# A fused decoder block on eight cores: the fourth visit's z projected next to its convolution, its rows and delta straight behind their inputs, and the last sums of the third visit behind the first unit inputs

## The chip, the cores and the metric

The kernel runs on the 8 cores of one Trainium2 chip, one batch element on each, with no exchange between the cores. The metric is the device time of the slowest core in microseconds. Each core has TensorE (PE in the rows; PEld is its weight loading), VectorE (DVE), ScalarE (ACT), GpSimd (POOL) and SyncE (SP), which issues all the DMAs of this kernel.

## What is computed

One decoder block over x of shape (8, 256, 256): two Mamba layers with a residual, cross attention with 16 heads, and a quantised feed-forward block, with a layer norm behind each of the three. The change lies in the second Mamba layer.

```python
def mamba(x, in_w, cw, cb, xp_w, dtp_w, dtp_b, A_log, Dp, out_w):
    xz = jnp.einsum('bld,ed->ble', x, in_w)
    xc, z = jnp.split(xz, 2, axis=-1)
    xp = jnp.pad(xc, ((0, 0), (D_CONV - 1, 0), (0, 0)))
    xc = sum((xp[:, k:k + Ln, :] * cw[:, k] for k in range(D_CONV))) + cb
    xc = jax.nn.silu(xc)
    dbl = jnp.einsum('ble,re->blr', xc, xp_w)
    dt, Bm, Cm = jnp.split(dbl, [DT_RANK, DT_RANK + D_STATE], axis=-1)
    dt = jax.nn.softplus(jnp.einsum('blr,er->ble', dt, dtp_w) + dtp_b)
    A = -jnp.exp(A_log)
    dA = jnp.exp(dt[..., None] * A)
    dBu = (dt * xc)[..., None] * Bm[:, :, None, :]
    # h = dA_t * h + dBu_t ; y = sum over the 16 states of h * C_t
    _, ys = jax.lax.scan(step, h0, (dA, dBu, Cm))
    y = ys + xc * Dp
    y = y * jax.nn.silu(z)
    return jnp.einsum('ble,de->bld', y, out_w)
for i in range(2):
    x = mamba(layernorm(x)) + x
```

## The kernel before

**Tiling.** The sequence of 256 tokens is cut into two tiles of 128. Two layers by two tiles make four visits, numbered 0 to 3; "the third visit" is v = 2, "the fourth" v = 3. A visit first prepares its inputs and then goes through 16 units, s = 0 to 15. A unit is one pair of the 16 states for two of the four chunks of 128 inner channels, so a tile of 128 partitions by 4 x 128 numbers.

**A visit's preparation**, as steps: `project_x`, `copy_x`, `convolve` (TensorE, with diagonal matrices of the taps), `silus` (ScalarE, to xc), `project_rows` (TensorE: the low-rank delta, B and C rows of xc), `copy_rows` (ScalarE, two copies to low_rows), `turn_rows` (TensorE), `b_diagonals` (VectorE), `project_dt` (TensorE), `softplus` (ScalarE, to dt), `scale_x` (VectorE, dt times xc), `turn_dtx` (TensorE), `copy_dtxT` (ScalarE). The second tile of a layer also needs `first_exponents` (GpSimd), `first_decays` (ScalarE) and `carry_over` (GpSimd), which carry the state across the tile's edge. SyncE stores the copied rows in DRAM and loads them back broadcast over all partitions as b_rows and c_rows. `project_z` (TensorE) writes z to the bank y_ps of the visit; `silu_z` (ScalarE) takes its silu, for the last visit from that bank. `silus` begins with a load of the silu table, the last `silu_z` ends with a load of the softplus table, `softplus` with a load of the exponential table.

**A unit's steps**: `unit_decay` (ScalarE, four exponentials, to decay or d_ps), `unit_input` (even units: TensorE, to u_ps; odd units: GpSimd from b_rows, to u_sb, and `add_carry`), `scan` (VectorE, to state), `weigh` (state times c_rows, to one of three buffers called weighted: VectorE for units 9, 11, 13 and 15, GpSimd for the others), `add_unit` (TensorE, four matmuls that add the weighed unit to y_ps; "sum s" below). Then `gate` (VectorE, y times silu of z), `turn_gated`, `copy_gated`, `project_out` and `add_out` finish the visit.

**What sets the order.** Each engine runs its instructions in the order of one table, `ORDER`, of 716 steps; every engine's part of the program goes through the whole table and issues the steps that are its own. SyncE follows a program of its own. Semaphores tie the engines together. Two waits matter here. A weighing may start only when the sum that used its buffer before is added, and TensorE's unit input needs the scan three units before:

```python
after(pool, y_added, g - RING + 1)          # weigh, GpSimd; VectorE has the same; RING = 3
after(pe, scanned, UNITS_N * v + s - 3)     # unit_input
ve.wait_ge(y_added, UNITS_N * (v + 1))      # gate
sp.wait_ge(rows_ready, v + 1)               # SyncE's store of the copied rows
```

Here g is 16 v + s, and y_added counts added sums. The line numbers in the rows are those of the kernel before; L1122 and L1123 are the two copies of `copy_rows`, L1114 `silu_z`, L1116 the softplus table load, L1101 `silus`, L1128 `softplus`, L1142 `copy_dtxT`, L1162 `unit_decay`, L1169 `copy_gated`, L708 `project_z`, L733 `project_dt`, L797 `add_unit`, L812 `turn_gated`, L825 `project_out`, L1326 `scan`, L1339 and L1721 the weighings on VectorE and GpSimd, L1355 `gate`, L1360 `add_out`, L1673 `first_exponents`, L1697 GpSimd's unit input.

Of the kernel before, what the change touches and what calls it, by code (L numbers as in the profile page):

```python
# [151 lines left out]
    ("weigh", 2, 11), ("silu_z", 2), ("turn_rows", 3), ("add_unit", 2, 10), ("silu_z", 3), ("add_unit", 2, 11),
    ("weigh", 2, 13), ("project_dt", 3), ("weigh", 2, 14), ("b_diagonals", 3), ("add_unit", 2, 12),
    ("add_unit", 2, 13), ("softplus", 3), ("scale_x", 3), ("first_exponents", 3), ("weigh", 2, 15), ("turn_dtx", 3),
    ("first_decays", 3), ("add_unit", 2, 14), ("copy_dtxT", 3), ("carry_over", 3, 0), ("add_unit", 2, 15),
    ("offset_x", 0), ("unit_decay", 3, 0), ("unit_input", 3, 0), ("gate", 2), ("unit_input", 3, 1),
    ("unit_decay", 3, 1), ("unit_input", 3, 2), ("scan", 3, 0), ("add_carry", 3, 1), ("unit_decay", 3, 2),
    ("unit_input", 3, 3), ("turn_gated", 2), ("scan", 3, 1), ("copy_gated", 2), ("add_carry", 3, 3),
    ("carry_over", 3, 1), ("unit_decay", 3, 3), ("scan", 3, 2), ("unit_input", 3, 5), ("project_out", 2),
    ("unit_decay", 3, 4), ("scan", 3, 3), ("weigh", 3, 0), ("unit_decay", 3, 5), ("unit_input", 3, 4), ("add_out", 2),  # L160
    ("weigh", 3, 1), ("statistics_f", 0), ("unit_decay", 3, 6), ("skip", 3), ("norm_f", 0), ("root_f", 0),
# [1662 lines left out]
```

How the kernel before makes its waits and increments, by code:

```python
    def after(eng, semaphore, count):  # L498
        if count > 0:
            eng.wait_ge(semaphore, count)
# [53 lines left out]
    def wait_copied(i):  # L554
        if i > 0:
            nc.tensor.wait_ge(pT_copied, i - by_dve(i))
        if by_dve(i):
            nc.tensor.wait_ge(dve_pT_copied, by_dve(i))
# [18 lines left out]
        @block.sync  # L578
# [14 lines left out]
                sp.dma_start(w[k].rearrange("p (k h) -> p k h", k=(KD, KH)[k]),  # L593
                             d[half].rearrange("(k p) h -> p k h", p=P)).then_inc(ffn_loaded[k], 16)
            sp.dma_start(skip_diag[0][:, :, :], d["skip_diag"][0]).then_inc(skip_diag_loaded[0], 16)
            sp.dma_start(ctxT, d["ctxT"]).then_inc(ctx_wk_loaded, 16)
            for k, tile_of, loaded in ((1, wk, ctx_wk_loaded), (2, wv, wv_loaded)):
                sp.dma_start(tile_of, d["wa"][k].rearrange("(k p) c -> p k c", p=P)).then_inc(loaded, 16)
            sp.dma_start(mask.rearrange("p (t l) -> p t l", t=TILES),
                         d["mask"].rearrange("(t p) c -> p t c", p=P)).then_inc(mask_loaded, 16)
            for v in range(VISITS):
                sp.wait_ge(rows_ready, v + 1)
                sp.dma_start(d["bc_rows"][v], low_rows[XB:XR, :]).then_inc(rows_stored, 16)
                sp.wait_ge(rows_stored, 16 * v + 16)
                after(sp, own_input_ready, UNITS_N // 2 * (v - 1))
# [4 lines left out]
                if v == 1:  # L611
                    sp.wait_ge(v_ps_ready, 1)
                    sp.wait_ge(off_ready, 1)
```

## Time and profile before

| | |
|---|---|
| three runs | 225.99, 228.79, 236.38 us; median 228.79 |
| profiled execution | 225.65 us |
| span of its slowest core, core 7 | 223.9 us, mean granted TensorE clock 0.987 |
| spans of the other cores | 220.4 to 223.6 us |
| busy share of that span | TensorE 86%, VectorE 76%, ScalarE 69%, GpSimd 57% |
| chain that ended last, by engine | TensorE 45%, ScalarE 27%, VectorE 11%, GpSimd 9% |

The span reaches from the first to the last instruction of a core; the execution's time has 1.75 us more around it. A row of the timeline gives the start, the duration, the engine, the line, the operation, what is written from what, and in brackets the idle time ahead of it with what ended it. Rows that follow each other closely are merged, with their count behind an x. The stretch that the change touches lies between 117 and 136 us of core 7's span.

### The profile page before, as it was taken

How to read it: one execution, taken by the hardware profiler on the slowest of the kernel's cores; microseconds unless marked ns; L12 is line 12 of the kernel's file. 1: busy time of each engine (PE TensorE's matmuls, PEld its weight loads, DVE VectorE, ACT ScalarE, POOL GpSimd, SP SyncE). 2: the span in 40 equal slices, each digit the busy share in tenths (PEclk: the TensorE clock that was granted, in tenths of full speed). 3: DMA queues.
4: the chain of work that ended last, by engine and by line, in shares of the span. 5: the costliest groups of instructions: out<-in, count | busy, mean ns of one | idle time of the engine just before them, and what ended most of it. 6: DMA issues, size and time to landing. Idle time of an engine off the chain costs nothing.

```text
span 223.9 us, 3884 instructions; the slowest of 8 cores (220.4 to 223.9 us)
## 1 busy us (share of the span) xinstructions
PE 193.0 (86%) x1300; PEld 145.4 (65%) x1300; DVE 169.5 (76%) x264; ACT 153.6 (69%) x449; POOL 128.6 (57%) x152
## 2 busy tenths in 40 slices
PE   2999978688879998999999989799999999887780
PEld 0685778646657887777996777677667646545540
DVE  1106869999799858999899568998947298778855
ACT  2375757899927897997798897299665259941500
POOL 6900044889889998979999579989821200000002
PEclk9999999999999999999999999799999999999997
DMA  5996399929000000620000390000000000000001
GB/s 82 292 307 201 78 250 268 323 69 403 1 0 3 0 0 7 173 108 0 3 0 0 72 346 14 0 0 3 0 0 3 0 0 4 1 3 0 0 0 47
DMA packets 7463, 17.14 MB, mean 77 GB/s; under 512 B 866, under 2 KB 4850, under 8 KB 6804
## 3 DMA queue, kind: packets, MB, share of 16 engines
q1 hardware_dynamic: 7444, 16.91, 24.8%
q8 instruction: 10, 0.16, 0.3%
q14 instruction: 9, 0.07, 0.1%
HBM read 16.58 MB, written 0.33 MB: 75 GB/s over the span
## 4 chain that ended last, share of the span: by engine, by line
PE 45%; ACT 27%; DVE 11%; POOL 9%; issue 7%; POOLq 0%; DVEq 0%; ACTq 0%
ACT d_ps L1162 7%; ACT decay L1162 6%; POOL weighted L1721 6%; PE y_ps L797 5%; PE y_ps L651 4%; PE u_ps L776 3%; ACT c_rows L1208 3%; DVE state L1326 3%; PE y_ps L708 2%; PE bank L890 2%; PE bank L902 2%; PE y_ps L916 2%; PE bank L733 2%; ACT L1098 2%; PE bank L825 2%
## 5 line engine op out<-in xcount | busy, mean ns | idle before, releaser
L1721 POOL TENSOR_TENSOR weighted<-state,c_rows 128x512 f32<-128x512 f32 x48 | 61.8, 1303 | 7.0 <-PE y_ps L797 5.1
L1697 POOL TENSOR_TENSOR u_sb<-dtx,b_rows 128x512 f32<-128x512 f32 x32 | 43.5, 1367 | 26.0 <-DMA b_rows<-bc_rows_dram 20.2
L1162 ACT ACTIVATE decay<-dt,negA 128x127 f32<-128x127 f32 x128 | 40.6, 390 | 2.3 <-DVE state L1326 2.3
L1326 DVE TENSOR_TENSOR_SCAN state<-d_ps,u_sb 128x512 f32<-128x512 f32 x32 | 38.7, 1208 | 4.4 <-POOL u_sb L1709 2.3
L1326 DVE TENSOR_TENSOR_SCAN state<-decay,u_ps 128x512 f32<-128x512 f32 x32 | 38.6, 1206 | 3.8 <-PE u_ps L783 1.5
L1162 ACT ACTIVATE d_ps<-dt,negA 128x127 f32<-128x127 f32 x128 | 39.4, 354 | 2.7 <-DVE state L1326 2.7
L797 PE MATMUL y_ps<-ident,weighted 128*128 128x128 f32 x256 | 36.9, 281 | 3.4 <-POOL weighted L1721 2.7
L797 PEld LDWEIGHTS y_ps<-ident,weighted 128*128 128x128 f32 x256 | 29.9, 145 | 9.3 <-POOL weighted L1721 5.8
L776 PE MATMUL u_ps<-b_diag,dtxT 128*128 128x256 f32 x128 | 33.1, 386 | 2.7 <-DVE state L1326 1.9
L1735 POOL TENSOR_TENSOR ln_rstd<-ln_var,minus_half 128x1 f32<-128x1 f32 x8 | 4.9, 606 | 52.3 <-DVE ln_var L1403 52.3
L776 PEld LDWEIGHTS u_ps<-b_diag,dtxT 128*128 128x128 f32 x128 | 22.6, 190 | 6.7 <-DVE state L1326 2.2
L1339 DVE TENSOR_TENSOR weighted<-state,c_rows 128x512 f32<-128x512 f32 x16 | 16.9, 1054 | 4.7 <-PE y_ps L797 3.7
L651 PE MATMUL y_ps<-zero_b 128*128 128x512 bf16 x41 | 13.5, 442 | 4.4 <-POOLq L1650 4.4
L690 PE MATMUL bank<-conv_in,conv_diag 128*128 128x128 f32 x128 | 15.0, 275 | 0.3 <-ACT conv_in L1092 0.3
L690 PEld LDWEIGHTS bank<-conv_in,conv_diag 128*128 128x128 f32 x128 | 14.7, 192 | 0.5 <-issue 0.5
L1208 ACT ACTIVATE c_rows<-bank,negmax 128x256 f32<-128x256 f32 x20 | 9.2, 476 | 4.2 <-DVE negmax L1449 4.1
L1298 DVE TENSOR_TENSOR b_diag<-ident,bank 128x1024 f32<-128x1024 f32 x4 | 4.8, 1209 | 9.3 <-PE bank L726 9.3
L651 PE MATMUL u_ps<-zero_b 128*128 128x512 bf16 x34 | 9.7, 380 | 1.1 <-DVE amax L1497 1.1
L651 PEld LDWEIGHTS y_ps<-zero_b 128*128 128x128 bf16 x41 | 4.2, 109 | 8.2 <-POOLq L1650 4.4
L676 PEld LDWEIGHTS bank<-hT,w_in 128*128 128x128 f32 x64 | 8.1, 200 | 1.4 <-issue 1.0
L676 PE MATMUL bank<-hT,w_in 128*128 128x128 f32 x64 | 8.4, 283 | 0.4 <-ACT hT L1085 0.4
L1449 DVE TENSOR_REDUCE negmax<-bank 128x2 f32<-128x512 f32 x10 | 6.4, 677 | 3.0 <-PE bank L893 3.0
(237 smaller groups left out, 351.6 us busy)
## 6 DMA issues: line engine op xcount, KB each, us to landing
c_rows<-bc_rows_dram SPq DMA_DIRECT2D x4, 1024.0 KB, 9.2
state<-in_ffn_w SPq DMA_DIRECT2D x2, 1024.0 KB, 12.8
b_rows<-bc_rows_dram SPq DMA_DIRECT2D x4, 512.0 KB, 6.0
w_mix<-in_w_mix SPq DMA_DIRECT2D x2, 674.0 KB
w_out<-in_w_out SPq DMA_DIRECT2D x2, 512.0 KB, 14.7
...
```

The costliest lines, as they stand in the source:

```text
L651: pe.matmul(free[:, :], zero_b[:, :], four, start=True, stop=True)
L676: mm = pe.matmul(half_bank(half)[:, e % 2 * W:(e % 2 + 1) * W], w_in[layer(v)][:, k * E + e * P:k * E + (e + 1) * P], hT[:, k, :], start=( ...
L690: mm = pe.matmul(half_bank(half)[:, e % 2 * W:(e % 2 + 1) * W], conv_diag[:, e * CONV + c, :], conv_in[layer(v)][:, e, tile(v) * W + c:til ...
L776: mm = pe.matmul(u_ps[g % 2][:, e * 2 * W:(e + 1) * 2 * W], dtxT[v % 2][:, (chunk(s) + e) * P:(chunk(s) + e + 1) * P], b_diag[v % 2][:, 2 ...
L797: mm = pe.matmul(y_ps[v % 2][:, (chunk(s) + e) * P:(chunk(s) + e + 1) * P], weighted[g % RING][:, e, n, :], ident[:, :], start=False, stop ...
L1162: a = nc.scalar.activation((decay if on_pe(s) else d_ps)[g // 2 % DECAYS][:, e, n, 1:], dt[v % 2][:, chunk(s) + e, 1:], ACT.Exp, scale=neg ...
L1208: a = nc.scalar.activation(probs[i % AHEAD][:, h, :], pair_bank(t, u)[:, h * L:(h + 1) * L], ACT.Exp, bias=negmax[i % AHEAD][:, h:h + 1], ...
L1326: nc.vector.tensor_tensor_scan(state[:, slot(s), :, :].rearrange("p c l -> p (c l)"), (decay if on_pe(s) else d_ps)[g // 2 % DECAYS][:, :, ...
L1339: nc.vector.tensor_tensor(weighted[g % RING][:, :, :, :], state[:, slot(s), :, :].rearrange("p (e n) l -> p e n l", e=2), c_rows[v % 2][:, ...
L1449: nc.vector.tensor_reduce(negmax[i % AHEAD][:, :], pair_bank(t, u)[:, :].rearrange("p (h l) -> p h l", h=2), AX.X, ALU.max, negate=True).t ...
L1697: nc.gpsimd.tensor_tensor(u_sb[g % 2][:, :, :, :], dtx[v % 2][:, chunk(s):chunk(s) + 2, :].unsqueeze(2).to_broadcast([P, 2, 2, W]), b_rows ...
L1721: nc.gpsimd.tensor_tensor(weighted[g % RING][:, :, :, :], state[:, slot(s), :, :].rearrange("p (e n) l -> p e n l", e=2), c_rows[v % 2][:, ...
```

## The change

Only the table changes, between the twelfth scan of the third visit and the third unit input of the fourth; every step is still there, and the tail of the table behind this place is the same. The core of the diff, with the lines that hold the steps that the text speaks of:

```diff
-    ("scan", 2, 12), ("unit_decay", 2, 14), ("convolve", 3, 1), ("weigh", 2, 7), ("scan", 2, 13),
-    ("unit_decay", 2, 15), ("weigh", 2, 8), ("silus", 3), ("add_unit", 2, 6), ("unit_input", 2, 14), ("weigh", 2, 9),
...
+    ("scan", 2, 12), ("unit_decay", 2, 14), ("convolve", 3, 1), ("project_z", 3), ("unit_input", 2, 14),
+    ("unit_input", 2, 15), ("add_unit", 2, 6), ("add_unit", 2, 7), ("unit_decay", 2, 15), ("silus", 3), ("silu_z", 2),
```

Since each engine takes only its own steps, what changes is read best from each engine's instructions. The lines of the kernel after are one lower than those of before.

ScalarE, from the silus of the fourth visit's convolution (xc1) to its exponential table load. zs0 and zs1 are the silus of z of the third and fourth visit, low_rows the two copies of the rows, dt1 the softplus. Before:

```order
L1101 ACTIVATE xc1<-bank1,w_mix1 128x128 x2
L1122 ACTIVATE low_rows<-bank0 16x128
L1123 ACTIVATE low_rows<-bank0 32x128
L1114 ACTIVATE zs0<-zs0 128x512
L1114 ACTIVATE zs1<-y_ps1 128x512
L1116 ACT_TABLE_LOAD
L1128 ACTIVATE dt1<-bank1 128x512
L1130 ACT_TABLE_LOAD
```

After:

```order
L1100 ACTIVATE xc1<-bank1,w_mix1 128x128 x2
L1113 ACTIVATE zs0<-zs0 128x512
L1113 ACTIVATE zs1<-y_ps1 128x512
L1115 ACT_TABLE_LOAD
L1121 ACTIVATE low_rows<-bank0 16x128
L1122 ACTIVATE low_rows<-bank0 32x128
L1127 ACTIVATE dt1<-bank1 128x512
L1129 ACT_TABLE_LOAD
```

The two copies of the rows moved from ahead of both silus of z and the table load to behind them.

TensorE, from the fourth visit's convolution on. Rows from weighted are sums of the third visit (the first in each list is sum 6), y_ps1 from w_mix1 and hT is z, bank0 from xc1 the row projection, bank0 from low_rows the turned rows, bank1 from dtw1 delta, and u_ps1 the input of unit 14. Before:

```order
L797 MATMUL y_ps0<-ident,weighted2 128x128 x4
L776 MATMUL u_ps1<-b_diag0,dtxT0 128x256 x2
L797 MATMUL y_ps0<-ident,weighted0 128x128 x4
L797 MATMUL y_ps0<-ident,weighted1 128x128 x4
L797 MATMUL y_ps0<-ident,weighted2 128x128 x4
L717 MATMUL bank0<-xc1,w_mix1 64x128 x4
L708 MATMUL y_ps1<-w_mix1,hT 128x512 x2
L726 MATMUL bank0<-ident,low_rows 128x16
L797 MATMUL y_ps0<-ident,weighted0 128x128 x4
L797 MATMUL y_ps0<-ident,weighted1 128x128 x4
L733 MATMUL bank1<-low_rows,dtw1 128x128 x4
L797 MATMUL y_ps0<-ident,weighted2 128x128 x4
```

After:

```order
L707 MATMUL y_ps1<-w_mix1,hT 128x512 x2
L775 MATMUL u_ps1<-b_diag0,dtxT0 128x256 x2
L796 MATMUL y_ps0<-ident,weighted2 128x128 x4
L796 MATMUL y_ps0<-ident,weighted0 128x128 x4
L716 MATMUL bank0<-xc1,w_mix1 64x128 x4
L796 MATMUL y_ps0<-ident,weighted1 128x128 x4
L725 MATMUL bank0<-ident,low_rows 128x16
L732 MATMUL bank1<-low_rows,dtw1 128x128 x4
L796 MATMUL y_ps0<-ident,weighted2 128x128 x4
L796 MATMUL y_ps0<-ident,weighted0 128x128 x4
L796 MATMUL y_ps0<-ident,weighted1 128x128 x4
L796 MATMUL y_ps0<-ident,weighted2 128x128 x4
```

z went to the front; sum 9 went from ahead of the row projection to behind delta, and sums 10 and 11 from ahead of delta to behind it. Further on, sums 14 and 15 went from ahead of the fourth visit's first unit input to behind it.

VectorE, from the last scan of the third visit (d_ps1) to the first scan of the fourth (decay0, u_ps0). weighted1, 0 and 2 are the weighings of units 11, 13 and 15. Before:

```order
L1326 SCALAR_TENSOR_TENSOR state<-d_ps1,u_sb1 128x512
L1339 TENSOR_TENSOR weighted1<-state,c_rows0 128x512
L1339 TENSOR_TENSOR weighted0<-state,c_rows0 128x512
L1298 TENSOR_TENSOR b_diag1<-ident,bank0 128x1024
L1306 TENSOR_TENSOR dtx1<-dt1,xc1 128x512
L1339 TENSOR_TENSOR weighted2<-state,c_rows0 128x512
L1355 TENSOR_TENSOR gated<-y_ps0,zs0 128x512
L1326 SCALAR_TENSOR_TENSOR state<-decay0,u_ps0 128x512
```

After:

```order
L1325 SCALAR_TENSOR_TENSOR state<-d_ps1,u_sb1 128x512
L1338 TENSOR_TENSOR weighted1<-state,c_rows0 128x512
L1297 TENSOR_TENSOR b_diag1<-ident,bank0 128x1024
L1305 TENSOR_TENSOR dtx1<-dt1,xc1 128x512
L1338 TENSOR_TENSOR weighted0<-state,c_rows0 128x512
L1338 TENSOR_TENSOR weighted2<-state,c_rows0 128x512
L1325 SCALAR_TENSOR_TENSOR state<-decay0,u_ps0 128x512
L1354 TENSOR_TENSOR gated<-y_ps0,zs0 128x512
```

The weighing of unit 13 went behind the diagonals and the scaling of x, and the gate behind the first scan. On GpSimd only one instruction moves: the input of unit 15 goes from behind the weighings of units 7 and 8 to ahead of them. SyncE's program is as it was.

## Rows read from the trace of the kernel before

**Rows 1.** Spans and granted clock of the cores: the slowest core.

```profile
core 7: 223.9 us, clock 0.987
```

**Rows 2.** Chain of waits: start, us, what; z's projection.

```profile
121.96 1.91 PE y_ps L708 x4
```

**Rows 3.** Timeline of ScalarE, core 7: third and fourth visit's preparation, and later waits.

```profile
86.14 1.28 ACT L1116 ACT_TABLE_LOAD   x1
87.43 0.27 ACT L1122 ACTIVATE low_rows<-bank 16x128 f32<-16x128 f32 x1
...
120.13 1.15 ACT L1101 ACTIVATE xc<-bank,w_mix 128x128 f32<-128x128 f32 x4
...
122.35 0.27 ACT L1123 ACTIVATE low_rows<-bank 32x128 f32<-32x128 f32 x1
122.65 0.63 ACT L1114 ACTIVATE zs<-zs 128x512 f32<-128x512 f32 x1
123.91 0.60 ACT L1114 ACTIVATE zs<-y_ps 128x512 f32<-128x512 f32 x1 [0.64 <-PE y_ps L708]
...
126.18 0.60 ACT L1128 ACTIVATE dt<-bank 128x512 f32<-128x512 f32 x1 [0.37 <-PE bank L733]
...
128.32 0.60 ACT L1142 ACTIVATE dtxT<-bank 128x512 f32<-128x512 f32 x1
...
132.32 0.57 ACT L1169 ACTIVATE gT<-bank 128x512 f32<-128x512 f32 x1
...
141.04 1.28 ACT L1162 ACTIVATE decay<-dt,negA 128x127 f32<-128x127 f32 x4 [2.33 <-DVE state L1326]
```

**Rows 4.** Timeline of TensorE, core 7, from 117 to 134 us.

```profile
117.43 0.60 PE L797 MATMUL y_ps<-ident,weighted 128*128 128x128 f32 x4
...
124.99 1.15 PE L733 MATMUL bank<-low_rows,dtw 17*128 17x128 f32 x8
...
131.17 0.64 PE L812 MATMUL bank<-ident,gated 128*128 128x128 f32 x4
...
133.04 1.97 PE L825 MATMUL bank<-w_out,gT 128*128 128x256 f32 x8 [0.81 <-ACT gT L1169]
```

**Rows 5.** Timeline of VectorE, core 7, from 118 to 136 us.

```profile
118.12 1.81 DVE L1339 TENSOR_TENSOR weighted<-state,c_rows 128x512 f32<-128x512 f32 x1 [0.17 <-issue]
...
129.19 0.69 DVE L1355 TENSOR_TENSOR gated<-y_ps,zs 128x512 f32<-128x512 f32 x1 [0.98 <-PE y_ps L797]
...
130.31 1.22 DVE L1326 TENSOR_TENSOR_SCAN state<-decay,u_ps 128x512 f32<-128x512 f32 x1 [0.43 <-PE u_ps L783]
...
132.43 1.22 DVE L1326 TENSOR_TENSOR_SCAN state<-d_ps,u_sb 128x512 f32<-128x512 f32 x1 [0.89 <-ACT decay L1162]
...
135.79 0.40 DVE L1360 TENSOR_TENSOR xm<-bank,xm 128x256 f32<-128x256 f32 x1
```

**Rows 6.** Timeline of GpSimd and SyncE's queue, core 7, 115 to 131 us.

```profile
115.65 3.73 POOL L1721 TENSOR_TENSOR weighted<-state,c_rows 128x512 f32<-128x512 f32 x3
...
124.08 0.32 SPq L607 DMA_DIRECT2D b_rows<-bc_rows_dram  x1
...
126.93 0.74 POOL L1673 TENSOR_TENSOR first_decay<-negA,dt 128x64 f32<-128x64 f32 x1 [0.44 <-ACT dt L1128]
...
130.72 1.28 POOL L1697 TENSOR_TENSOR u_sb<-dtx,b_rows 128x512 f32<-128x512 f32 x1 [1.37 <-DMA b_rows<-bc_rows_dram]
```

**Rows 7.** Timeline of GpSimd on core 0: the same multiplication.

```profile
127.49 1.28 POOL L1697 TENSOR_TENSOR u_sb<-dtx,b_rows 128x512 f32<-128x512 f32 x1
```

**Rows 8.** Windows of 1 us, core 7: PE, PEld, DVE, ACT, POOL busy, PEclk, DMA.

```profile
140.00:141.00 1.00, 0.00 (x0) 0.00 (x0) 1.00 (x2) 0.00 (x0) 1.00 (x3) 1.00 0.00 0
...
142.00:143.00 1.00, 0.65 (x6) 0.57 (x6) 0.96 (x3) 0.32 (x2) 1.00 (x4) 0.92 0.00 0
...
144.00:145.00 1.00, 1.00 (x7) 1.00 (x6) 1.00 (x2) 0.00 (x0) 0.92 (x2) 0.50 0.00 0
...
146.00:147.00 1.00, 1.00 (x7) 0.52 (x6) 1.00 (x2) 1.00 (x5) 0.26 (x1) 0.87 0.00 0
```

More of the change, by code:

```diff
@@ L152 @@
[L152 to L161, printed above, removed]
@@ new lines @@
+    ("turn_dtx", 3), ("first_decays", 3), ("copy_dtxT", 3), ("add_unit", 2, 13), ("weigh", 2, 7), ("scan", 2, 13),
+    ("weigh", 2, 8), ("weigh", 2, 9), ("scan", 2, 14), ("weigh", 2, 10), ("scan", 2, 15), ("weigh", 2, 12),
+    ("weigh", 2, 11), ("weigh", 2, 14), ("b_diagonals", 3), ("scale_x", 3), ("first_exponents", 3), ("weigh", 2, 13),
+    ("weigh", 2, 15), ("carry_over", 3, 0), ("offset_x", 0), ("unit_decay", 3, 0), ("unit_input", 3, 0),
+    ("unit_decay", 3, 1), ("unit_input", 3, 1), ("add_unit", 2, 14), ("add_unit", 2, 15), ("scan", 3, 0), ("gate", 2),
@@ new lines @@
+    ("scores", 0, 0), ("scan", 3, 8), ("unit_decay", 3, 10), ("unit_input", 3, 11), ("maximum", 0, 0),
+    ("add_unit", 3, 4), ("unit_decay", 3, 11), ("unit_input", 3, 10), ("add_carry", 3, 9), ("maximum", 0, 1),
+    ("weigh", 3, 5), ("exps", 0, 0), ("scan", 3, 9), ("unit_input", 3, 12), ("exps", 0, 1), ("add_carry", 3, 11),
+    ("weigh", 3, 6), ("scan", 3, 10), ("unit_decay", 3, 12), ("turn_probs", 0, 0), ("turn_probs", 0, 1),
+    ("weigh", 3, 7), ("scan", 3, 11), ("add_unit", 3, 5), ("copy_probs", 0, 0), ("add_unit", 3, 6),
@@ new lines @@
+    ("unit_decay", 3, 15), ("weigh", 3, 11), ("add_carry", 3, 15), ("scores", 0, 2), ("weigh", 3, 12),
+    ("weigh", 3, 13), ("offset_x", 1), ("add_unit", 3, 11), ("scan", 3, 15), ("add_unit", 3, 12), ("weigh", 3, 14),
+    ("weigh_values", 0, 0), ("maximum", 0, 4), ("maximum", 0, 5), ("add_bias", 0), ("exps", 0, 4),
+    ("add_unit", 3, 13), ("weigh", 3, 15), ("add_unit", 3, 14), ("exps", 0, 5), ("turn_probs", 0, 4),
+    ("add_unit", 3, 15), ("copy_probs", 0, 4), ("turn_probs", 0, 5), ("gate", 3), ("copy_probs", 0, 5),
@@ L219 @@
+    ("add_carry", 3, 6), ("add_carry", 3, 8), ("add_carry", 3, 10), ("add_carry", 3, 12), ("add_carry", 3, 14),
 ]
```

111 lines of the change are left out of this document (52 added, 59 removed).

## The prediction

> **What bounds the kernel now.** I read the granted clock and span of each core, then the chain of waits of the slowest core, then that core's engines row by row from 117 to 142 us. Core 7 is the slowest: its span is 223.9 us [rows 1], inside an execution of 225.65 us, so 1.75 us lie around the span. Times below are on core 7's span clock.
>
> In the stretch that the table rewrites, the chain runs through the preparation of the fourth visit. TensorE projects the rows, then z for 1.91 us [rows 2], then turns the rows and adds weighted sums. ScalarE waits for none of that for long: it copies the rows until 122.62, does the two silus of z (0.63 and 0.60 us), loads the softplus table, and waits 0.37 us for delta [rows 3]. VectorE gates the third visit at 129.19, scans the first unit at 130.31 after 0.43 us of waiting for its input, and the second at 132.43 after another 0.89 us [rows 5]. That second scan is the row to watch. Its input is made by GpSimd, which sat idle 1.37 us until the broadcast of the B rows had landed at 130.72; the broadcast was issued at 124.08, after the store of the rows that ScalarE copies [rows 6]. So two strings set the fourth visit's start on this core: copied rows, store, broadcast, GpSimd input, second scan; and delta, exponents, transposed inputs, first scan. They end within 2 us of each other, and both must move for a gain.
>
> **The change part by part.**
>
> *z ahead of the rows on TensorE.* The 1.91 us of z [rows 2] move from behind the row projection to right behind the convolution. There they fill time in which the silus, which end at 120.13 + 1.15 = 121.28 [rows 3], are not ready anyway. The fourteenth unit's input and the add of sum 6 move behind it: the add stood at 117.43 [rows 4] and comes at about 117.4 + 1.9 + 0.9 = 120.2. VectorE's weighing of unit 9 waits for that add through the ring of three buffers; it started at 118.12 [rows 5] and starts at about 120.9. The scans of units 14 and 15 are queued behind it and come 1.7 to 2.4 us later, ending near 124.2. Nothing of the fourth visit's scans hangs on them: delta is not ready before 125.8. Cost 0 on the path, with that as cover.
>
> *Both silus of z, and the table load, ahead of the copies of the rows on ScalarE.* This is the term that decides. From 121.28 come 0.63 + 0.60 + 1.28 us with some 0.02 us between each, to 123.86, and then two copies of 0.27 us, to 124.42. Before, the second copy ended at 122.35 + 0.27 = 122.62 [rows 3]. The copied rows are 1.80 us later. The third visit already runs in this order, and there the first copy starts at 87.43, where the load from 86.14 ends: the copy does wait out the load [rows 3]. The store, the broadcast's issue and its landing are paced from the copy and SyncE has nothing else queued, so the B rows are there at 130.72 + 1.80 = 132.52. GpSimd multiplies for 1.28 us [rows 6] and adds the carry; the second scan, 1.71 us behind 130.72 before, starts at 134.23 instead of 132.43: **+1.80 us**.
>
> The Trainium skill, page "ScalarE: Activation LUTs", section "What ACT_TABLE_LOAD costs", puts a switch of tables at about 2.66 us, a load of 1.28 and a drain of 1.38. The trace agrees with the load and not with the drain, since the copy begins as the load ends. By the page the term would be 3.2 us; the sum goes by the row.
>
> *Rows and delta straight behind their inputs.* The rows are turned at about 124.5 and delta is projected at about 124.65 for 1.15 us [rows 4], to 125.80. The softplus starts at 125.85, where it started at 126.18: 0.33 us earlier, and its table is already there. This is the whole of what the string of delta can win at its head.
>
> *The last sums of the third visit behind it.* Sums 9 to 12 now stand on TensorE behind delta's projection. GpSimd's weighing 12 may start only when sum 9 is added (three buffers again), so at about 126.4, add 9 following delta's projection at once and taking 0.60 us like the add of 117.43 [rows 4]; before, it stood behind no such wait. Weighings 12 and 14 take 3.73 / 3 = 1.24 us each [rows 6], to 128.9. The first exponents stand behind them: they started at 126.93 and took 0.74 us [rows 6], and now end near 129.65. Then ScalarE's exponential of them and the copy of the transposed inputs end at about 130.5, against 128.32 + 0.60 = 128.92: 1.6 us later. TensorE's first unit input needs that copy, and the first scan, which stood at 130.31 [rows 5], 1.39 us behind its end, comes at 131.9. I bound this string by -0.3 (the adds and weighings do not hold it) and +2.4 us (each weighing also loses what the one slow weighing of 1.81 us lost on VectorE [rows 5], split over two); 1.6 is the sum of rows.
>
> *Gate behind the first scan, sums 14 and 15 behind the first unit input.* TensorE adds them at 131.9 to 132.8, the first scan ends at 133.1, and the gate of 0.69 us fits before 134.23, with 0.4 us to spare. It costs nothing there, covered by the wait for the B rows; without that cover it would cost its 0.69. But the gated tile is turned at 133.9 where it was turned at 131.17 [rows 4]. That takes 0.64 us, so ScalarE copies it from 134.6 to 135.15 against 132.32 [rows 3], and the decay of the fourth unit, queued behind that copy, ends near 136.35. The fourth scan could start at 134.23 + 2.25 = 136.48, so the decay just makes it. The output projection, 1.97 us [rows 4], ends at 137.3, and VectorE's add of the output follows the fourth scan: it stood at 135.79 [rows 5], 3.36 us behind the second scan, and comes at 137.59.
>
> *After that.* From the add of the output on, VectorE walks through normalisations one behind the other, and the others wait for it: ScalarE sat 2.33 us at 141.04 [rows 3]. That slack swallows what TensorE and ScalarE lose beyond VectorE's 1.80, and gives nothing back of the 1.80 itself. The rest of the program is in unchanged order.
>
> **Sum.** 225.65 + 1.80 = 227.45 us for the profiled execution, 0.8% slower. The runs of before were 225.99, 228.79 and 236.38; the median of 228.79 lies 3.1 us over the profiled time. The mean of the profiled and the two lower runs is 226.8, and with 1.8 it gives **228.6 us**, which I take as the time. About 2% is what a measurement of this kernel can tell from no change, so the likeliest verdict is no difference.
>
> **Rivals.**
>
> *The clock falls in the new hole (the slower side).* TensorE has nothing between sum 8 (to about 122.6) and the turned rows (124.5), and again about 1.2 us before the first unit input. Before, TensorE was 0.00 busy from 140 to 141, and within five windows, from 142 (0.92 granted) to 147 (0.87), the granted clock fell to 0.50, which is 1.2 of 2.4 GHz, and came back: (0.08 + 0.13) x 2 us at the ends and three windows at 0.50 between them make about 3.4 us [rows 8]. The new hole of 1.9 us is no shorter than that idle microsecond. TensorE's work in such a stretch takes twice as long, so one costs at most 3.4 / 2 = 1.7 us, and here it would lie on delta, the adds and the first inputs. One gives 228.6 + 1.7 = 230.3. It decides for "slower by over 2%" from the point where two such stretches fall on the path: 1.8 + 3.4 = 5.2 us, 232.0. For it speaks the row of before; against it, that the matrix engine is busy between the two holes. The Trainium skill, page "TensorE: Matmul & The Clock Gate", section "HAM oscillation — how this bites in real kernels", says that each wait long enough re-throttles the engine, which is this rival.
>
> *The strings do not bind as I read them (no change, or a gain).* On core 0 GpSimd began the same multiplication at 127.49 with no idle time before it [rows 7], so the B rows are not always late. If they come with time to spare, and the weighings keep clear of the exponents, only the 0.33 us of delta remains: 225.3 on the profiled time, 226.5 on mine. Against it: the weighings' wait is in the order of instructions, and gives 1.6 us without any DMA. A gain over 2% would need 4.5 us, more than all of VectorE's idle time in these rows.
>
> *The change only shuffles slack.* If the later walk of VectorE has hidden slack, or the clock no longer falls at 143, up to 1.7 of the 1.8 comes back: 226.9.
>
> **How the numbers follow.** Forecast, +1.0 to +2.6 us: 0.55, of which 0.02 beyond 2% by the spread of the runs. Clock: 0.25, of which 0.16 beyond 2%. No binding: 0.08, of which 0.02 a gain over 2%. Slack: 0.07. The rest, 0.05, I do not see: 0.03 a gain over 2%, 0.02 a loss over 2%. So faster by over 2% 0.02 + 0.03 = 0.05, slower 0.02 + 0.16 + 0.02 = 0.20, within 2% 0.75. The range reaches from the profiled time's end of the "no binding" case, 225.3, to two clock stretches with 0.4 us of spread, 232.4.
>
> **What would show it.** Right: the softplus table load directly behind the two silus and the copies of the rows some 1.8 us later against the silus of x; GpSimd waiting for sum 9 before weighing 12; the second scan of the fourth visit 1.8 us later while the gate stands before it; the same distance from there to the end. Wrong: no idle time of GpSimd before weighing 12, B rows landing early, or a clock of 0.50 between 124 and 134.

## The result, and the profile after

The changed kernel is slower by 1.1%: the ratio to the kernel before is **1.0112, interval 1.0081 to 1.0143**, less than the 2% from which it would count as slower. The median over 20 runs is 234.47 us (227.48 to 240.26), against 227.05 us for 20 runs of before (225.25 to 239.27). Ten of the 20 runs of after, those of 238.85 us and more, had two cores at a mean granted clock near 0.86, as cores 6 and 7 of the profiled execution had (0.873 and 0.864), and eight of before lie as high (236.38 and more), so the 234.47 mixes two populations, and the ratio is taken from the others (227.48 to 230.08 for after).

The cores of the profiled execution of after (239.16 us), in answer to [rows 1]; only cores 0 to 5 are read here:

```profile
core 2: 225.2 us, clock 0.973
...
core 4: 226.4 us, clock 0.969
...
core 6: 237.3 us, clock 0.873
```

Cores reach the fourth visit at different times, so all events are compared from one mark on the same core, the start of ScalarE's silus of the convolution ("the mark"; 120.13 on core 7 of before, 118.17 on core 3 of after). Times behind the mark, in us:

| | before, all cores | after, core 3 |
|---|---|---|
| second copy of the rows ends | 2.49 | 4.02 |
| softplus of delta starts | 6.05 | 5.27 |
| weighing 14 ends | 6.35 | 9.39 |
| first exponents start | 6.79 | 9.36 |
| first scan starts | 10.18 | 12.26 |
| second scan starts | 11.3 on four cores, 12.3 to 12.8 on the four that wait for B rows | 13.98 |
| add of the output starts | 15.16, and 15.66 to 16.18 | 17.87 |

ScalarE on core 3 of after, in answer to [rows 3]:

```profile
119.19 0.65 ACT L1113 ACTIVATE zs<-zs 128x512 f32<-128x512 f32 x1
...
120.34 1.28 ACT L1115 ACT_TABLE_LOAD   x1
121.63 0.27 ACT L1121 ACTIVATE low_rows<-bank 16x128 f32<-16x128 f32 x1
121.92 0.27 ACT L1122 ACTIVATE low_rows<-bank 32x128 f32<-32x128 f32 x1
123.44 0.60 ACT L1127 ACTIVATE dt<-bank 128x512 f32<-128x512 f32 x1 [1.25 <-PE bank L732]
...
128.30 0.26 ACT L1146 ACTIVATE first_decay<-first_decay 128x64 f32<-128x64 f32 x1 [2.96 <-POOL first_decay L1672]
128.46 0.58 ACT L1141 ACTIVATE dtxT<-bank 128x512 f32<-128x512 f32 x1
```

The copies stand behind silus and load, as planned. Then ScalarE is idle for 2.96 us, waiting for GpSimd's exponents of delta. TensorE on the same core, in answer to [rows 2, 4]; the first row is z:

```profile
115.50 1.88 PE L707 MATMUL y_ps<-w_mix,hT 128*128 128x512 f32 x4
...
122.25 0.23 PE L725 MATMUL bank<-ident,low_rows 16*128 16x16 f32 x1 [1.52 <-ACT low_rows L1122]
122.25 1.15 PE L732 MATMUL bank<-low_rows,dtw 17*128 17x128 f32 x8
123.33 3.72 PE L796 MATMUL y_ps<-ident,weighted 128*128 128x128 f32 x16
...
129.09 1.13 PE L775 MATMUL u_ps<-b_diag,dtxT 128*128 128x256 f32 x4 [1.13 <-ACT dtxT L1141]
```

z takes the same time as before, in its new place. The 16 matmuls at 123.33 are sums 9 to 12, four each; sum 9 is what GpSimd waits for. GpSimd, in answer to [rows 6]:

```profile
124.33 3.23 POOL L1720 TENSOR_TENSOR weighted<-state,c_rows 128x512 f32<-128x512 f32 x2 [3.72 <-PE y_ps L796]
127.53 0.74 POOL L1672 TENSOR_TENSOR first_decay<-negA,dt 128x64 f32<-128x64 f32 x1
...
129.50 1.27 POOL L1696 TENSOR_TENSOR u_sb<-dtx,b_rows 128x512 f32<-128x512 f32 x1
```

The last row is the one that waited 1.37 us for the B rows before [rows 6]. It has no wait now, though its rows were requested 1.5 us later: GpSimd itself is late. Of cores 0 to 5 only cores 1 and 4 still wait there to speak of, 1.25 and 0.33 us. VectorE, in answer to [rows 5]:

```profile
125.14 1.30 DVE L1338 TENSOR_TENSOR weighted<-state,c_rows 128x512 f32<-128x512 f32 x1 [0.38 <-PE y_ps L796]
127.09 1.02 DVE L1338 TENSOR_TENSOR weighted<-state,c_rows 128x512 f32<-128x512 f32 x1 [0.66 <-PE y_ps L796]
130.43 1.22 DVE L1325 TENSOR_TENSOR_SCAN state<-decay,u_ps 128x512 f32<-128x512 f32 x1 [2.32 <-PE u_ps L782]
131.57 0.67 DVE L1354 TENSOR_TENSOR gated<-y_ps,zs 128x512 f32<-128x512 f32 x1
132.15 1.21 DVE L1325 TENSOR_TENSOR_SCAN state<-d_ps,u_sb 128x512 f32<-128x512 f32 x1
...
134.90 1.22 DVE L1325 TENSOR_TENSOR_SCAN state<-d_ps,u_sb 128x512 f32<-128x512 f32 x1 [0.42 <-ACT d_ps L1161]
136.04 0.40 DVE L1359 TENSOR_TENSOR xm<-bank,xm 128x256 f32<-128x256 f32 x1
```

VectorE is idle for 2.32 us, then scans, gates, and scans again without a pause: the gate stands in the open. The wait for the decay, 0.42 us, was there before too (0.39 on core 0). The windows of core 3, in answer to [rows 8] (PE, PEld, DVE, ACT, POOL busy, granted clock, DMA share and GB/s):

```profile
121.00:122.00 1.00, 0.00 (x0) 0.00 (x0) 1.00 (x2) 0.96 (x3) 0.00 (x0) 1.00 0.00 0
...
123.00:124.00 1.00, 1.00 (x8) 0.88 (x7) 0.80 (x1) 0.56 (x1) 0.00 (x0) 0.80 0.07 16
124.00:125.00 1.00, 1.00 (x7) 1.00 (x6) 0.69 (x1) 0.98 (x2) 0.67 (x1) 0.50 0.30 115
...
127.00:128.00 1.00, 0.97 (x9) 0.73 (x7) 0.91 (x1) 0.00 (x0) 1.00 (x2) 1.00 0.96 389
```

Behind the new hole the granted clock falls to 0.50, 1.2 GHz. It did so on all of cores 0 to 5 but core 4, for about 3 us, on core 2 for nearly 7.

**Where the time is, in one sum.** The slowest of cores 0 to 5 of after is core 4 (226.4 us), the slowest of before core 7 (223.9). Core 4 reaches the mark at 120.45 instead of 120.13 (+0.32), the add of the output 17.87 behind it instead of 15.66 (+2.21), the fourth visit's gate 28.35 behind that instead of 29.39 (-1.04), and the end 59.73 behind the gate instead of 58.75 (+0.98, beside a fall of the clock at 205 to 209 us that core 7 had not). Together +2.47 us, 1.1% of 225.65. The last term comes from code that the change did not touch, and a single pair of cores can't tell how much of the ratio it makes. The -1.04 is real too: cores of before that wait for B rows lose 0.5 to 1.0 us more behind the add of the output, among it one VectorE operation of a norm that takes 0.98 on core 7 instead of 0.48 us, while the cores without that wait need 28.34.

### The profile page after: what moved, and what is told of

Same layout as the page of the kernel before. It is cut to its first block, busy times and chain, and to the rows that moved or that the text cites. A ratio compares the mean times of both kernels' runs of the same rounds, so it can differ in the third digit from the quotient of the medians.

```text
span 237.4 us, 3884 instructions; the slowest of 8 cores (222.9 to 237.4 us)
## 1 busy us (share of the span) xinstructions
PE 215.1 (91%) x1300; PEld 163.3 (69%) x1300; DVE 169.0 (71%) x264; ACT 153.5 (65%) x449; POOL 129.2 (54%) x152
## 4 chain that ended last, share of the span: by engine, by line
PE 28%; POOL 7%; DVE 6%; ACT 5%; issue 5%; POOLq 0%; DVEq 0%; ACTq 0%
POOL weighted L1720 4%; PE y_ps L796 4%; PE u_ps L775 3%; ACT c_rows L1207 3%; POOL u_sb L1696 3%; PE bank L889 2%; PE y_ps L915 2%; PE bank L901 2%; PE d_ps L992 1%; PE bank L892 1%; PE y_ps L650 1%; PE bank L824 1%; PE bank L650 1%; PE u_ps L824 1%; PE y_ps L949 1%
## 5 line engine op out<-in xcount | busy, mean ns | idle before, releaser
L1720 POOL TENSOR_TENSOR weighted<-state,c_rows 128x512 f32<-128x512 f32 x48 | 61.8, 1301 | 17.4 <-PE y_ps L796 14.8
L796 PE MATMUL y_ps<-ident,weighted 128*128 128x128 f32 x256 | 41.6, 309 | 2.0 <-POOL weighted L1720 1.1
L775 PE MATMUL u_ps<-b_diag,dtxT 128*128 128x256 f32 x128 | 40.2, 452 | 0.3 <-ACT dtxT L1141 0.2
L796 PEld LDWEIGHTS y_ps<-ident,weighted 128*128 128x128 f32 x256 | 34.5, 159 | 7.8 <-issue 2.2
L775 PEld LDWEIGHTS u_ps<-b_diag,dtxT 128*128 128x128 f32 x128 | 27.4, 228 | 6.6 <-issue 2.1
L1338 DVE TENSOR_TENSOR weighted<-state,c_rows 128x512 f32<-128x512 f32 x16 | 16.0, 1004 | 8.9 <-PE y_ps L796 8.1
L650 PE MATMUL y_ps<-zero_b 128*128 128x512 bf16 x41 | 14.5, 468 | 4.4 <-POOLq L1649 4.4
L689 PE MATMUL bank<-conv_in,conv_diag 128*128 128x128 f32 x128 | 17.1, 299 | 0.0
L689 PEld LDWEIGHTS bank<-conv_in,conv_diag 128*128 128x128 f32 x128 | 16.8, 215 | 0.1
L675 PEld LDWEIGHTS bank<-hT,w_in 128*128 128x128 f32 x64 | 8.7, 213 | 1.3 <-issue 0.8
L675 PE MATMUL bank<-hT,w_in 128*128 128x128 f32 x64 | 9.0, 297 | 0.2 <-ACT hT L1084 0.2
```

The costliest lines, as they stand in the source:

```text
L650: pe.matmul(free[:, :], zero_b[:, :], four, start=True, stop=True)
L675: mm = pe.matmul(half_bank(half)[:, e % 2 * W:(e % 2 + 1) * W], w_in[layer(v)][:, k * E + e * P:k * E + (e + 1) * P], hT[:, k, :], start=( ...
L689: mm = pe.matmul(half_bank(half)[:, e % 2 * W:(e % 2 + 1) * W], conv_diag[:, e * CONV + c, :], conv_in[layer(v)][:, e, tile(v) * W + c:til ...
L775: mm = pe.matmul(u_ps[g % 2][:, e * 2 * W:(e + 1) * 2 * W], dtxT[v % 2][:, (chunk(s) + e) * P:(chunk(s) + e + 1) * P], b_diag[v % 2][:, 2 ...
L796: mm = pe.matmul(y_ps[v % 2][:, (chunk(s) + e) * P:(chunk(s) + e + 1) * P], weighted[g % RING][:, e, n, :], ident[:, :], start=False, stop ...
L1338: nc.vector.tensor_tensor(weighted[g % RING][:, :, :, :], state[:, slot(s), :, :].rearrange("p (e n) l -> p e n l", e=2), c_rows[v % 2][:, ...
```

## The experiments

Each was timed in 5 rounds beside the kernel before. "Add of the output" is always measured from the mark.

**Copies of the rows ahead of both silus of z.** One part of the change undone:

```diff
-    ("silus", 3), ("silu_z", 2), ("project_rows", 3), ("silu_z", 3), ("copy_rows", 3),
+    ("silus", 3), ("project_rows", 3), ("copy_rows", 3), ("silu_z", 2), ("silu_z", 3),
```

> The changed kernel with one part undone: ScalarE copies the rows ahead of both silus of z and the softplus table load, as before the change; TensorE, VectorE and GpSimd stay in the changed order. The changed kernel stands at a ratio of 1.011 to the kernel before, some 2.5 us. Theory A (the B rows, copied 1.8 us later, set the start of the fourth visit): the 1.8 us come back and the ratio falls to about 1.003. Theory B (the sums behind delta hold the weighings of units 12 and 14, these the first exponents): the copies come 1.8 us earlier, so delta's projection and sums 9 to 11 behind it do too, TensorE's hole ahead of the turned rows is gone, the clock stays at 1.00, and the exponents no longer wait for weighings: all of it comes back, ratio 0.998 to 1.001. Both fall if the ratio stays above 1.008.

Ratio **1.0014, 0.9991 to 1.0038**. ScalarE on core 0:

```profile
121.58 0.27 ACT L1122 ACTIVATE low_rows<-bank 16x128 f32<-16x128 f32 x1 [0.95 <-PE bank L717]
121.87 0.27 ACT L1123 ACTIVATE low_rows<-bank 32x128 f32<-32x128 f32 x1
```

The copies end 2.65 behind the mark, and the first scan starts at 10.36 instead of 12.26 (at 11.4 on two cores whose clock fell at 127 to 128 us). The cores add the output at 15.97 to 17.24. Almost the whole loss went with this one exchange. But it moves both strings at once: the B rows are requested 1.4 us earlier, and the turned rows, delta, sum 9 and the weighings behind it all come earlier too. It can't tell which of the two had been paid for.

**Sums 9 and 10 ahead of the turned rows, 11 ahead of delta.** The weighings' string is relieved, the copies stay late:

```diff
-    ("add_unit", 2, 8), ("turn_rows", 3), ("project_dt", 3), ("add_unit", 2, 9), ("add_unit", 2, 10),
-    ("softplus", 3), ("add_unit", 2, 11),
+    ("add_unit", 2, 8), ("add_unit", 2, 9), ("add_unit", 2, 10), ("turn_rows", 3), ("add_unit", 2, 11),
+    ("project_dt", 3), ("softplus", 3),
```

> The changed kernel with another part undone: sums 9 and 10 stand ahead of the turned rows and sum 11 ahead of delta's projection; the copies of the rows stay behind the table load, 1.8 us late. This one separates the two theories. Theory A (the late B rows decide): nothing to speak of comes back, the second scan of the fourth visit stays where it is, ratio 1.007 to 1.011. Theory B (the sums decide, through weighing 12, weighing 14 and the first exponents): GpSimd weighs unit 12 in the hole, the exponents are ready 1.2 to 1.6 us earlier, the hole of TensorE is partly filled so that the clock falls on fewer cores, and the ratio is 1.002 to 1.005; on cores where the B rows then come last, GpSimd shows idle time that ends with their DMA.

Ratio **1.0067, 1.0044 to 1.0090**. Weighing 14 ends at 6.96 instead of 9.39 and the exponents start at 7.47 instead of 9.36, but the first scan still starts at 11.9 to 12.4. TensorE on core 0 shows why:

```profile
126.41 0.63 PE L746 MATMUL bank<-ident,dtx 128*128 128x128 f32 x4 [0.92 <-DVE dtx L1305]
127.02 1.08 PE L796 MATMUL y_ps<-ident,weighted 128*128 128x128 f32 x4
127.90 1.92 PE L775 MATMUL u_ps<-b_diag,dtxT 128*128 128x256 f32 x4
```

The four matmuls of the first unit input take 1.92 us where they took 1.13 in after: the clock was at 0.50 here on all eight cores. The new place of the sums has a price too: delta now stands behind sum 11, which waits for VectorE's weighing, and the softplus starts at 6.74 instead of 5.27. The ratio lies between the two theories' ranges and decides nothing; the run with both cures below follows from it.

**z alone, in the kernel before.** `project_z` of the fourth visit right behind the convolution, the rest of the table as before:

```diff
-    ("convolve", 3, 1), ("weigh", 2, 7),
+    ("convolve", 3, 1), ("project_z", 3), ("weigh", 2, 7),
...
-    ("scan", 2, 15), ("project_z", 3), ("copy_rows", 3),
+    ("scan", 2, 15), ("copy_rows", 3),
```

> The kernel before with one part of the change alone: z of the fourth visit is projected right behind its convolution; all else in the order of before. Both theories: delta is no longer projected behind z, ScalarE need not wait 0.64 us for z between its two silus, and the softplus starts up to 0.9 us earlier; on cores where the B rows come early the first scan follows by 0.5 to 0.9 us, ratio 0.996 to 0.998. Rival: the add of sum 6 behind z delays VectorE's weighing of unit 9 and with it the scans of units 14 and 15 by 2 us, the diagonals of B start no earlier, and GpSimd's weighings 10 to 14 come later: ratio 1.000 to 1.003.

Ratio **1.0033, 1.0012 to 1.0054**. The move alone is a small loss. ScalarE on core 3:

```profile
122.75 0.27 ACT L1121 ACTIVATE low_rows<-bank 16x128 f32<-16x128 f32 x1 [1.80 <-PE bank L716]
```

Unit inputs and sums that stood ahead of the row projection are now queued behind z, the projection comes later, and the copies end at 3.51 instead of 2.49. The softplus stays at 6.10, the B rows come later: GpSimd waits 2.1 to 3.1 us for them on four cores, and their add of the output goes to 16.4 to 17.4. The ratio is close to the rival's range, the reason is not the rival's: weighing 14 ends no later than before (6.24 against 6.35). The prediction's "Cost 0 on the path" for z's move therefore does not hold by itself; in the changed order the copies wait for the table load, and on core 3 the row projection ends at 120.15, ahead of the first copy at 121.63.

**Zero matmuls in the new hole.** After, with 5 matmuls of zeros into the free bank ahead of the turned rows:

```diff
             def turn_rows(v):
 
+                if v == VISITS - 1:
+                    keep_clock(bank[1], 5)
```

> The changed kernel with five matmuls of zeros of 0.27 us each in TensorE's hole ahead of the turned rows of the fourth visit, into a bank that nobody needs then; they change no result. In the changed kernel the granted clock falls to 0.50 at 123 to 127 us on five of six undisturbed cores, right behind that hole. If that fall costs time: the clock stays at 1.00 there, sums 9 to 12 take 0.45 us each again instead of about 0.9, the exponents come 0.3 to 1.0 us earlier, ratio 1.006 to 1.010 against 1.011. If the fall is harmless, because GpSimd's weighings pace the sums anyway: 1.011 as it was.

Ratio **1.0050, 1.0027 to 1.0073**. TensorE on core 3:

```profile
121.06 1.24 PE L650 MATMUL bank<-zero_b 128*128 128x512 bf16 x5
...
123.83 1.53 PE L798 MATMUL y_ps<-ident,weighted 128*128 128x128 f32 x12
```

Three sums in 1.53 us, where core 3 of after needed 3.72 for four, the fourth waiting for weighing 12. No core falls between 100 and 200 us. And yet the end of weighing 14, the first scan (12.26) and the add of the output (17.87) stand where core 3 of after had them. Weighing 12 starts at 5.90 instead of 6.16, but the two weighings then take 3.49 instead of 3.23 us, beside VectorE's scaling of x and its two weighings, and end at 9.39 all the same. On core 3 the fall had cost nothing. It had cost cores 1 and 2 0.3 and 0.5 us (18.17 and 18.38).

**Both together.** After, with the sums early as above, 2 zero matmuls ahead of the turned rows and 3 ahead of the transposed inputs:

```diff
+                if v == VISITS - 1:
+                    keep_clock(bank[1], 2)
...
+                if v == VISITS - 1:
+                    add_zeros(y_ps[0], 3)
```

> The changed kernel with two cures at once: sums 9 and 10 ahead of the turned rows and sum 11 ahead of delta (so that the weighings 12 and 14 do not push the exponents of delta late), and zero matmuls on TensorE in its two holes (2 ahead of the turned rows, 3 of about 0.27 us each ahead of the transposed inputs) so that the granted clock stays at 1.00. Theory A (the weighings' string and the clock, together, are the whole loss): delta's softplus about 6.5 us behind the silus of x, first scan at 10.6 to 11.0, second at 12.2 to 12.6, add of the output near 16.4; ratio to before 1.001 to 1.004, below the 1.0050 of the kernel with only zeros and the 1.0067 of the one with only the sums. Rival B (the late copies and B rows hold the second scan): first scan early but GpSimd idle over 1.5 us ahead of its input on most cores, second scan not before 13.0, ratio 1.005 to 1.007 again.

Ratio **1.0064, 1.0042 to 1.0086**: the rival's. VectorE and, in the last row, GpSimd on core 7, the slowest:

```profile
130.85 1.22 DVE L1329 TENSOR_TENSOR_SCAN state<-decay,u_ps 128x512 f32<-128x512 f32 x1 [1.50 <-PE u_ps L786]
...
134.34 1.22 DVE L1329 TENSOR_TENSOR_SCAN state<-d_ps,u_sb 128x512 f32<-128x512 f32 x1 [1.69 <-issue]
...
137.71 0.40 DVE L1363 TENSOR_TENSOR xm<-bank,xm 128x256 f32<-128x256 f32 x1
...
132.64 1.27 POOL L1700 TENSOR_TENSOR u_sb<-dtx,b_rows 128x512 f32<-128x512 f32 x1 [2.52 <-DMA b_rows<-bc_rows_dram]
```

The first scan did come at 10.85, as theory A said, but GpSimd sat idle 2.52 us for its B rows, and the second scan came at 14.34 behind the mark. Five of the eight cores wait so, 1.4 to 2.5 us; on four of them the B rows set the second scan, and they add the output at 17.1 to 17.7. On three cores (one of the five among them) the clock fell all the same, at 125 to 129 us; their first scan comes at 11.8 to 12.0 and their add of the output at 17.4 to 17.6. Core 2 alone has neither: second scan at 12.57, add of the output at 16.46. So with the weighings out of the way two things hold the cores back here, the late B rows and the clock, about equally.

**Gate and sums 14 and 15 back to their old places**, with the 5 zero matmuls:

```diff
-    ("unit_input", 3, 0), ("unit_decay", 3, 1), ("unit_input", 3, 1), ("add_unit", 2, 14),
-    ("add_unit", 2, 15), ("scan", 3, 0), ("gate", 2),
+    ("add_unit", 2, 14), ("add_unit", 2, 15), ("unit_input", 3, 0), ("unit_decay", 3, 1),
+    ("unit_input", 3, 1), ("gate", 2), ("scan", 3, 0),
```

> The changed kernel with 5 zero matmuls ahead of the turned rows (clock kept, 1.0050 by itself) and, beside that, sums 14 and 15 ahead of the first unit input and the gate ahead of the first scan, as in the kernel before. Theory A (the gate behind the first scan costs its own 0.57 us between the first and second scan, and the late turned gated tile another 0.4 us at the fourth scan, but gate ahead costs the wait for sum 15): the fourth scan without a wait for the decay, the add of the output 0.3 to 1.0 us earlier against the silus than 17.87; ratio 1.001 to 1.004. Rival B (the gate's place only trades: the two sums delay the first unit input by 1.2 us and the gate stands 0.7 us ahead of the first scan): first scan at 13.0 to 13.6 instead of 12.26, add of the output at 17.6 to 18.4, ratio 1.004 to 1.008.

Ratio **1.0076, 1.0048 to 1.0104**. VectorE on core 0:

```profile
128.89 0.69 DVE L1356 TENSOR_TENSOR gated<-y_ps,zs 128x512 f32<-128x512 f32 x1 [0.75 <-PE y_ps L798]
130.47 1.22 DVE L1327 TENSOR_TENSOR_SCAN state<-decay,u_ps 128x512 f32<-128x512 f32 x1 [0.89 <-PE u_ps L784]
131.61 1.20 DVE L1327 TENSOR_TENSOR_SCAN state<-d_ps,u_sb 128x512 f32<-128x512 f32 x1
...
135.45 0.40 DVE L1361 TENSOR_TENSOR xm<-bank,xm 128x256 f32<-128x256 f32 x1
```

The gate fits into VectorE's wait, the first scan stays at 12.26, and the add of the output comes at 17.24 instead of 17.87. So by the rows the place of the gate and of sums 14 and 15 costs 0.63 us. The ratio shows none of it: four cores now wait 0.5 to 1.2 us for the B rows, and two of them, whose clock fell at 144 us, take 29.6 and 29.7 instead of 28.35 us from the add of the output to the fourth gate. The theory's event came, its ratio did not.

**The copies ahead, with zeros in two holes.** The first experiment's kernel with 4 zero matmuls ahead of the transposed inputs and 4 ahead of the ninth unit's input:

```diff
+                if (v, s) == (VISITS - 1, 8):
+                    add_zeros(y_ps[1], 4)
```

> The kernel with the copies of the rows ahead of both silus of z (1.0014 by itself, clock fallen on four cores) plus 4 zero matmuls in each of the two holes behind which its clock fell: ahead of the transposed inputs and ahead of the ninth unit's input of the fourth visit. If the falls of the clock are what is left of its loss: no window below 1.00 from 100 to 200 us, ratio 0.996 to 1.000. If they are not, or the zeros stand in the way of the first unit inputs: 1.001 to 1.003.

Ratio **0.9982, 0.9957 to 1.0007**. No core falls between 100 and 200 us, and all eight add the output at 15.96 to 16.02. The ratio is in the range expected for the clock as the rest of this order's loss, but its interval still holds 1.

**The kernel before, with zeros ahead of the ninth unit's input**, the same edit alone:

> The kernel before with 4 zero matmuls, of about 0.27 us each, ahead of the ninth unit's input of the fourth visit, in the idle 1.57 us of TensorE behind which its own clock fell on two cores. If that fall costs the slowest core what its rows show (29.4 instead of 28.3 us from the add of the output to the fourth gate): ratio 0.995 to 0.998. If the walk of VectorE hides it: 0.999 to 1.001.

Ratio **0.9958, 0.9932 to 0.9984**: the one version here that computes everything and is faster than both kernels. TensorE on core 6:

```profile
138.84 1.02 PE L656 MATMUL y_ps<-zero_b 128*128 128x512 bf16 x4
140.58 1.13 PE L778 MATMUL u_ps<-b_diag,dtxT 128*128 128x256 f32 x4 [0.72 <-DVE state L1328]
```

The idle 1.57 us is now 0.72 and no core falls from 100 to 200 us. The ratio is as expected, the reason only in part. Cores that wait for B rows still take 28.8 to 29.6 us from the add of the output to the fourth gate, so most of what I had put down to the clock there belongs to those late cores.

**Without the fourth visit's B rows.** Three kernels whose GpSimd inputs of the fourth visit use the third visit's B rows, so that nothing waits for the broadcast. They leave the fourth visit's own B rows out of the result, and their times only serve to price that wait:

```diff
+                if v == VISITS - 1:
+                    after(sp, own_input_ready, UNITS_N // 2 * (v - 1) + 1)
+                    sp.dma_start(b_rows[v % 2][:, :, :],
+                                 d["bc_rows"][v - 1][HALF_N:N].unsqueeze(0).to_broadcast([P, HALF_N, W])).then_inc(b_rows_loaded, 16)
                 sp.wait_ge(rows_ready, v + 1)
...
```

First, after with the 5 zero matmuls:

> The changed kernel with 5 zero matmuls ahead of the turned rows (clock kept, 1.0050 by itself), and the B rows of the fourth visit out of play: GpSimd's inputs of that visit use the third visit's B rows, loaded long before, so this part of the output is left out of the computation; the store of the rows and the C rows stay as they are. Prediction's reading (the second scan waits for the B rows, 1.54 us late): the add of the output comes well before 17.87 us behind the silus of x, and the ratio falls below 1.003. Rival (the weighings' string decides, the B rows land before it): add of the output at 17.87 on every core, ratio 1.004 to 1.006.

Ratio **1.0082, 1.0052 to 1.0112**, and on all eight cores the same times as with the rows: first scan 12.26, add of the output 17.87. Taking the suspect away altogether gains nothing. Second, the sums early, with zeros, of which two more stand behind the turned rows than in the run with both cures (2, 2 and 3 instead of 2 and 3):

> The changed kernel with sums 9 and 10 ahead of the turned rows and 11 ahead of delta, zero matmuls for the clock (2 ahead of the turned rows, 2 behind them, 3 ahead of the transposed inputs), and the B rows of the fourth visit taken from the third as in the run beside it (that part is left out of the computation). If the two strings together are the loss: first scan 10.85, second 12.57, add of the output 16.46 on all cores whose clock stays up, none bound by a DMA; ratio 1.000 to 1.003 against 1.0064 with the B rows in play. If something else holds this order back: 1.005 or more.

Ratio **0.9996, 0.9977 to 1.0015**, against 1.0064 with the B rows in play. VectorE on core 7:

```profile
129.85 1.22 DVE L1336 TENSOR_TENSOR_SCAN state<-decay,u_ps 128x512 f32<-128x512 f32 x1 [1.49 <-PE u_ps L793]
...
131.57 1.21 DVE L1336 TENSOR_TENSOR_SCAN state<-d_ps,u_sb 128x512 f32<-128x512 f32 x1
...
135.46 0.40 DVE L1370 TENSOR_TENSOR xm<-bank,xm 128x256 f32<-128x256 f32 x1
```

The add of the output is at 16.46 on all cores, from 17.87. No core's clock falls between 100 and 200 us, so against the 1.0064 two things are gone, the B rows' wait and the fall on three cores. The clean pair is this run and the one before it: both have no B rows to wait for and no fall, they differ in the place of sums 9 to 11 (and in the zeros), and 1.41 us and a ratio of 1.0082 against 0.9996 lie between them. Third, the kernel before with 4 zero matmuls:

> The kernel before with 4 zero matmuls ahead of the ninth unit's input of the fourth visit (0.9958 by itself), and the fourth visit's B rows taken from the third (that part is left out of the computation). All cores then scan the second unit at 11.31 and add the output at 15.16 us behind the silus of x, where the slowest were 0.5 to 0.85 us later: ratio 0.992 to 0.995 if that lateness reaches the end of the slowest core, 0.995 to 0.997 if the slowest core is another.

Ratio **0.9937, 0.9916 to 0.9959**. All cores add the output at 15.15 and need 28.34 us from there to the gate. The point estimate lies 0.2% below that of the run with the rows, with overlapping intervals.

**A version meant to be fast**: the copies ahead, gate and sums 14 and 15 in their old places, zeros in both holes.

> A version meant to be fast: the changed order with the copies of the rows ahead of both silus of z, sums 14 and 15 ahead of the first unit input and the gate ahead of the first scan, and 4 zero matmuls ahead of the transposed inputs and ahead of the ninth unit's input. From the gate's run (0.63 us earlier) and the copies' run (add of the output at 15.98): first scan 10.4, second 11.5, add of the output 15.35 on cores that the B rows do not hold, 15.7 to 16.2 on the others; ratio 0.995 to 0.998, level with the kernel before with zeros. If the sums ahead of the first input cost it their time: first scan 11.0, ratio 0.998 to 1.001.

Ratio **1.0006, 0.9981 to 1.0030**, no gain; it lies in the range expected for sums that cost the first input their time. VectorE on core 3:

```profile
129.77 0.69 DVE L1359 TENSOR_TENSOR gated<-y_ps,zs 128x512 f32<-128x512 f32 x1 [0.99 <-PE y_ps L801]
...
133.30 1.22 DVE L1330 TENSOR_TENSOR_SCAN state<-d_ps,u_sb 128x512 f32<-128x512 f32 x1 [1.27 <-POOL u_sb L1713]
```

With the weighings early there is no free wait for sum 15: the first scan goes from 10.37 to 10.93, and the B rows held four cores, to 15.7 to 16.8; the other four add the output at 15.45.

## Why the prediction failed where it did

The forecast of the change was +1.80 us on 225.65, a ratio of 1.008, inside "within 2%"; measured 1.0112, interval from 1.0081. The ratio's nearness is no proof of the reasons. By steps:

- **The base of the absolute time failed: "The mean of the profiled and the two lower runs is 226.8".** It left out the 236.38, one of the three runs at hand, and the range ended at 232.4. The median of after is 234.47, made by runs of that kind. That the forecast of 228.6 lies amid the other runs, 227.48 to 230.08, says nothing for the mechanism.
- **The step of the mechanism that failed: "This is the term that decides", the late copies and with them the B rows, +1.80 us.** The copies came 1.53 later (4.02 against 2.49; the silus and copies overlap by some 0.1 us each, which I had counted end to end). And the B rows did not decide: GpSimd has no wait for them on four of six cores, and without them nothing moved (1.0082 and 17.87 us on every core). The second scan came at 13.98 behind the mark, where I had said 14.10, but for another reason; that this number came close was luck.
- **What stood in their place: the weighings' string.** I had it, priced at +1.6 and bounded by +2.4, and let it lose to the B rows. The first scan came 2.08 us later. Its head was right: weighing 12 started 6.16 behind the mark on core 3 (5.90 to 6.86 on the six cores), forecast 6.27, waiting for sum 9. The mis-sized term is the two weighings, 2.49 forecast and 3.23 measured: they ran while VectorE weighed too, its two taking 1.30 and 1.02 us instead of 0.67. That was my upper bound's reason, and I took the sum without it. The Trainium skill, page "SBUF — State Buffer", section "Who interferes with whom", has VectorE and GpSimd exclude each other at the ports they share instead of sharing them; the rows fit it, 0.74 us more on GpSimd's side being about one of VectorE's weighings of 0.67.
- **"It costs nothing there", the gate behind the first scan: wrong.** Its cover was to be the wait for the B rows. As that wait went, the gate stood between two scans, 0.59 us. 2.08 + 0.59 and 0.04 at the fourth scan are the 2.71 us by which cores without B-row waits came later (15.16 to 17.87). For core 7, which had waited, it is 2.21.
- **"so the decay just makes it", the fourth scan: wrong.** The first scan missed its forecast by 0.49 us, and the gate, the turned tile and ScalarE's copy behind it came late with it. The fourth scan waited 0.42 us for its decay and started 2.75 us behind the second, forecast 2.25. This is why the add of the output came 2.21 and not 1.80 later for a core like core 7, although the second scan did not miss.
- **"gives nothing back of the 1.80 itself": partly wrong.** The cores that no longer wait for B rows get 0.5 to 1.0 us back behind the add of the output. That step took the walk of VectorE as the same on all cores; [rows 5] of core 7 alone could not show it. It leaves +2.21 - 1.04 = 1.2 us for a core like core 7, near the 1.0050 of the kernel whose clock is kept.
- **The clock rival, 0.25: its event came, its price did not.** It fell behind the new hole on five of six cores, but cost 0 on three of them and 0.3 and 0.5 us on two, not 1.7. The zeros took the ratio from 1.0112 to 1.0050 in one run and the same order stands at 1.0082 in another, so the point estimates put the clock's share at 0.3% to 0.6% of the time; the intervals of 1.0112 and 1.0082 overlap, and more than 0.5 us is not seen in the rows of the stretch. It is not settled closer. The Trainium skill, page "TensorE: Matmul & The Clock Gate", section "HAM oscillation — how this bites in real kernels", has a long enough wait throttle the engine again; the windows agree, 0.50 at 124 us behind an empty microsecond at 121.
- **Delta earlier: right in kind.** The softplus started 0.78 us earlier, forecast 0.33, and none of it reached the first scan, which waited for the exponents behind the weighings.
- **The rival that the strings do not bind** is refuted. The weighings' string binds: with the B rows gone and the clock kept, its relief alone moves the add of the output from 17.87 to 16.46 and the ratio from 1.0082 to 0.9996. The B rows bind behind it: once the weighings are relieved, they hold four cores 0.7 to 1.2 us (17.1 to 17.7 instead of 16.46). The strings end so close together that the first hides the second. What stays open is why the broadcast lands early on some cores and late on others.
